# Attention over twelve heads: TensorE's program without a loop, and two pieces of side work moved in time

### What does this kernel compute?

```python
pos = jnp.arange(Sx)
ids = jnp.clip(pos[:, None] - pos[None, :], -(MAX_LEN - 1), MAX_LEN - 1) + (MAX_LEN - 1)
pos_k = (rel_table @ Wpk + bpk)[ids].reshape(Sx, Sx, H, D)
pos_q = (rel_table @ Wpq + bpq)[ids].reshape(Sx, Sx, H, D)
scores = jnp.einsum('bhid,bhjd->bhij', q, k)
scores = scores + jnp.einsum('bhid,ijhd->bhij', q, pos_k)
scores = scores + jnp.einsum('ijhd,bhjd->bhij', pos_q, k)
scores = scores / math.sqrt(D * 3.0)
attn = jax.nn.softmax(scores, axis=-1)
out = jnp.einsum('bhij,bhjd->bhid', attn, v)
out = out.transpose(0, 2, 1, 3).reshape(Bx, Sx, EMB)
return out @ Wo + bo
```

### What was edited?

- TensorE's step list is written out for all heads; the other engines keep their loops. The jump of ACT's and DVE's loops moves from step 36 to step 48 of a head, because `LEAD` is now 128 - 80.
- The 20 chunks of each half go to steps 6 to 31 of it, in three of every four steps; the step left out is the one in which TensorE sums values.
- Key biases are made 80 steps ahead instead of 64 (`UL`, `AHEAD`). The first 80 units are made ahead of the first score, two beside each of the chunks 0 to 15. SyncE writes group t + 8 in tick t, and reads group t in the same tick instead of three ticks later.

```diff
--- before.py
+++ after.py
@@ -757,10 +757,13 @@
     SB, XR, TB_, PR, OB = 3, 4, 2, 8, 2
     PS = IB // 2 * UB
     CP = 20
-    CHUNK0 = 12
+    CHUNK0 = 6
+    CHUNKS = [s for s in range(CHUNK0, PS) if s % 4]
     GH = UH // UG
+    AHEAD = 8
+    UL = UH + AHEAD * UG
     LATE = 48
-    READ = 3
+    assert len(CHUNKS) == CP
     BP = 6 * P
     PAIR = (0, B * BP + 2 * P)
     ZERO = B * BP
@@ -839,19 +842,25 @@
         def last_head(h):
             return isinstance(h, int) and h == H - 1
 
-        TURN, OUT, OVER = 3, 9, UH + 32
-        LEAD = 36
+        TURN, OUT, OVER = 3, 9, UH + 34
+        LEAD = 2 * UH - UL
         STEPS = UH + LEAD
 
-        def heads(engine, step):
+        def heads(engine, step, unrolled=False):
 
             for s in range(LEAD):
                 step([(0, s)])
-            with nc.Fori(0, H - 2, engines=[engine.engine], hint_back_edge=True) as h:
+            def turn(h):
                 for s in range(LEAD, LEAD + UH):
                     step([(h, s)] if s < UH else [(h, s), (h + 1, s - UH)])
-            for s in range(LEAD, LEAD + UH):
-                step([(H - 2, s)] if s < UH else [(H - 2, s), (H - 1, s - UH)])
+
+            if unrolled:
+                for h in range(H - 2):
+                    turn(h)
+            else:
+                with nc.Fori(0, H - 2, engines=[engine.engine], hint_back_edge=True) as h:
+                    turn(h)
+            turn(H - 2)
             for s in range(LEAD, STEPS):
                 step([(H - 1, s)])
 
@@ -859,14 +868,18 @@
 
             if s >= UH:
                 return None
-            pair, c = 1 - s // PS, s % PS - CHUNK0
-            if not 0 <= c < CP or (pair == 0 and last_head(h)):
+            pair = 1 - s // PS
+            if s % PS not in CHUNKS or (pair == 0 and last_head(h)):
                 return None
+            c = CHUNKS.index(s % PS)
             return pair, c, h * (2 * CP) + (CP + (CP if pair == 0 else 0) + c)
 
         def key_unit(h, s):
 
-            return None if s >= UH or last_head(h) else (h + 1, s)
+            if s >= UH:
+                return None
+            to, v = h + (s + UL) // UH, (s + UL) % UH
+            return None if isinstance(to, int) and to >= H else (to, v)
 
         def columns(ib):
 
@@ -921,23 +934,17 @@
                              ).then_inc(s_os, 16)
 
             def tick(h, t):
-                first, last = isinstance(h, int) and h == 0, last_head(h)
+                last = last_head(h)
+                to, g = h + (t + GH + AHEAD) // GH, (t + AHEAD) % GH
+                if not (isinstance(to, int) and to >= H):
+                    sp.wait_ge(s_uc, to * UH + UG * (g + 1))
+                    sp.sem_inc(s_go, 1)
+                    write_key_bias(g)
                 if not last:
-                    sp.wait_ge(s_uc, h * UH + (UH + UG * (t + 1)))
+                    sp.wait_ge(s_sum, h * UH + (UG * (t + 1) + SB))
                     sp.sem_inc(s_go, 1)
-                    write_key_bias(t)
-                if t < READ and not first:
-                    g = GH - READ + t
-                    sp.wait_ge(s_sum, h * UH + SB)
-                    sp.sem_inc(s_go, 1)
-                    sp.wait_ge(s_uw[g % UR], h * (16 * GH // UR) + 16 * (g // UR + 1))
-                    read_key_bias(g)
-                elif t >= READ and not last:
-                    g = t - READ
-                    sp.wait_ge(s_sum, h * UH + (UG * (g + 1) + SB))
-                    sp.sem_inc(s_go, 1)
-                    sp.wait_ge(s_uw[g % UR], h * (16 * GH // UR) + 16 * (GH // UR + g // UR + 1))
-                    read_key_bias(g)
+                    sp.wait_ge(s_uw[t % UR], h * (16 * GH // UR) + 16 * (GH // UR + t // UR + 1))
+                    read_key_bias(t)
                 if t in (12, 20, 28):
                     store(h, (t - 12) // 8)
                 if t == 6 and not last:
@@ -960,7 +967,7 @@
                     store(h, IB - 1)
                 if t == 9:
                     load_sums(h)
-                if t == 21:
+                if t == 19:
                     store_inverses(h)
 
             TURNED = 22
@@ -968,18 +975,17 @@
                 sp.sem_inc(s_od[i], 16)
             sp.sem_inc(s_os, 16)
             load_g(0, 0)
-            for g in range(GH):
+            for g in range(GH + AHEAD):
                 sp.wait_ge(s_ua, g + 1)
                 sp.wait_ge(s_ud, g + 1)
-                write_key_bias(g)
-                if g >= READ:
-                    sp.wait_ge(s_uw[(g - READ) % UR], 16 * ((g - READ) // UR + 1))
-                    read_key_bias(g - READ)
+                if g == GH:
+                    sp.wait_ge(s_kb[0], 16 * GH // 2)
+                write_key_bias(g % GH)
+                if 3 <= g < GH + 3:
+                    sp.wait_ge(s_uw[(g - 3) % UR], 16 * ((g - 3) // UR + 1))
+                    read_key_bias(g - 3)
                 if g == GH // 2:
                     load_g(0, 1)
-            for g in range(GH - READ, GH):
-                sp.wait_ge(s_uw[g % UR], 16 * (g // UR + 1))
-                read_key_bias(g)
             for t in range(TURNED):
                 tick(0, t)
             with nc.Fori(0, H - 2, engines=[sp.engine], hint_back_edge=True) as h:
@@ -1015,7 +1021,7 @@
             with nc.Fori(0, H - 1, engines=[pool.engine], hint_back_edge=True) as h:
                 for s in range(UH):
                     shift(h, s)
-                    if s == PS + 2:
+                    if s == PS:
                         pool.wait_ge(s_ts, h * (16 * 2 * 3) + 16 * 2 * 3)
                         pool.wait_ge(s_bias, h * (2 * CP) + 2 * CP)
                         pool.sem_inc(s_tb, 1)
@@ -1052,10 +1058,10 @@
         def _(act):
             act.sem_inc(s_ex, TB_)
             act.sem_inc(s_ov, 1)
-            act.sem_inc(s_uc, UH)
-
-            for v in range(0, UH, 2):
-                cols = columns(v // UB)
+            act.sem_inc(s_uc, UL)
+
+            for v in range(0, UL, 2):
+                cols = columns(v % UH // UB)
                 act.wait_ge(s_u, v + 1)
                 if v >= UR * UG:
                     act.wait_ge(s_uw[v // UG % UR], 16 * (v // UG // UR))
@@ -1106,8 +1112,8 @@
             dve.wait_ge(s_z, 3)
             dve.wait_ge(s_kb[0], 16 * GH // 2)
             for c in range(CP):
-                if c % 2 == 0 and LATE + c < UH:
-                    copy_key_bias(LATE + c + 1)
+                if LATE + 2 * c < UL:
+                    copy_key_bias(LATE + 2 * c + 1)
                 add_bias(c, 0, c)
 
             def step(at):
@@ -1218,17 +1224,17 @@
                 s_free, tile = (s_ua, SC) if v % 2 == 0 else (s_ud, TU)
                 if v >= 4:
                     pe.wait_ge(s_free, v // 2 - 1)
-                key_bias(tile[:, v // 2 % 2], 0, v).then_inc(s_u, 1)
+                key_bias(tile[:, v // 2 % 2], v // UH, v % UH).then_inc(s_u, 1)
 
             for v in range(LATE):
                 first_key_bias(v)
             for c in range(CP):
-                if c % 2 == 0 and LATE + c < UH:
-                    first_key_bias(LATE + c)
-                    first_key_bias(LATE + c + 1)
+                if LATE + 2 * c < UL:
+                    first_key_bias(LATE + 2 * c)
+                    first_key_bias(LATE + 2 * c + 1)
                 bias(c, 0, c)
-            pe.wait_ge(s_ua, UH // 2)
-            pe.wait_ge(s_ud, UH // 2)
+            pe.wait_ge(s_ua, UL // 2)
+            pe.wait_ge(s_ud, UL // 2)
 
             def step(at):
                 for h, s in at:
@@ -1253,7 +1259,7 @@
                     if (s - OUT + 1) % 4 == 0 and 0 <= q < UH // 4:
                         sum_values(h, q)
 
-            heads(pe, step)
+            heads(pe, step, unrolled=True)
 
 
 def residual_block(nc, dram, keep):
```

### What does the profiler show before the change?

The page is one execution under the profiler, slowest core; times in us unless marked ns, Lnnn a source line. Parts: engine busy times, 40 slices in busy tenths (PEclk is TensorE's granted clock), DMA queues, the critical chain, the costliest instruction groups (busy, mean ns, idle before and its releaser), DMA issues. The chain is left out here.

```text
span 1833.8 us, 53640 instructions
## 1 busy us (share of the span) xinstructions
PE 1462.9 (80%) x17336; PEld 1114.4 (61%) x17336; DVE 1195.8 (65%) x3132; ACT 917.5 (50%) x1758; POOL 987.9 (54%) x1092
## 2 busy tenths in 40 slices
PE   5000434499989898998989898998989999597996
PEld 3000211277768686876868687776868777474666
DVE  1699873476767576775767676775757767455543
ACT  0000363176666565666666666675766754322330
POOL 7756131066656565665656566665657667701220
PEclk9999855599999999999999999999999999855777
DMA  2100079979888888998888898888888971120005
GB/s 48 35 0 1 6 206 324 306 252 310 264 293 268 258 281 273 291 286 267 277 278 265 274 295 287 276 271 292 265 270 286 306 249 41 38 56 8 1 0 181
DMA packets 269471, 375.20 MB, mean 205 GB/s; under 512 B 28316, under 2 KB 213668, under 8 KB 264542
## 3 DMA queue, kind: packets, MB, share of 16 engines
q1 hardware_dynamic: 267234, 371.19, 63.6%
q0 software_dynamic: 2048, 1.18, 0.5%
HBM read 175.00 MB, written 197.22 MB: 203 GB/s over the span
## 5 line engine op out<-in xcount | busy, mean ns | idle before, releaser
L1011 POOL TENSOR_TENSOR X<-X,mx 128x512 f32<-128x512 f32 x768 | 791.2, 1041 | 500.1 <-DVE mx L1140 499.2
L1072 ACT ACTIVATE UK<-UP 128x384 f32<-128x384 f32 (+1 forms) x704 | 383.0, 544 | 392.5 <-PE UP L1163 390.7
L1078 ACT ACTIVATE PT<-TU 128x512 f32<-128x512 f32 x768 | 457.8, 596 | 51.4 <-PE TU L1200 48.0
L1200 PE MATMUL TU<-ident,X 128*128 128x128 f32 x3072 | 472.2, 276 | 1.8 <-POOL X L1011 1.5
L1200 PEld LDWEIGHTS TU<-ident,X 128*128 128x128 f32 x3072 | 381.8, 142 | 43.8 <-issue 6.3
L1102 DVE TENSOR_TENSOR XQ<-BI,XQ 128x512 f32<-128x512 f32 x480 | 332.0, 692 | 82.2 <-PE BI L1175 47.3
L1140 DVE CUSTOM_DVE_ANT_0 X<-SC,XQ 128x512 f32<-128x512 f32 x384 | 261.6, 686 | 183.2 <-PE SC L1191 181.4
L1191 PE MATMUL SC<-FX,gB 96*128 96x256 bf16 (+2 forms) x1536 | 306.0, 281 | 56.6 <-issue 46.7
L1140 DVE CUSTOM_DVE_ANT_1 X<-SC,XQ 128x512 f32<-128x512 f32 x384 | 263.3, 687 | 121.5 <-PE SC L1191 112.7
L1175 PE MATMUL BI<-FX,TT 96*128 96x64 bf16 (+1 forms) x4608 | 301.7, 220 | 28.0 <-DVE XQ L1102 25.3
L1175 PEld LDWEIGHTS BI<-FX,TT 96*128 96x128 bf16 x4608 | 238.6, 107 | 89.7 <-DVE XQ L1102 66.1
(11 more groups left out here) (227 smaller groups left out, 1126.0 us busy)
## 6 DMA issues: line engine op xcount, KB each, us to landing
ubD_scratch<-UK SPq DMA_DIRECT2D x192, 512.0 KB, 6.6
ubD_scratch<-UK SPq DMA_DIRECT2D x192, 384.0 KB, 4.8
XQ<-ubD_scratch SPq DMA_DIRECT2D x192, 384.0 KB, 6.6
XQ<-ubD_scratch SPq DMA_DIRECT2D x192, 256.0 KB, 4.8
gB<-gD_scratch SPq DMA_DIRECT2D x96, 192.0 KB
gB<-gD_scratch SPq DMA_DIRECT2D x96, 128.0 KB
gD_scratch<-gparts SPq DMA_DIRECT2D x48, 192.0 KB, 2.9
gB<-gD_scratch SPq DMA_DIRECT2D x96, 64.0 KB
```

Source lines behind the costliest of these rows:

```text
L1011: pool.tensor_tensor(X[:, s % XR, :], X[:, s % XR, :], mx[:, s % XR:s % XR + 1].to_broadcast([P, S]), ALU.subtract).then_inc(s_sh, 1)
L1072: act.activation(UK[:, v // UG % UR, v % UG, cols], UP[:, cols], ACT.Copy).then_inc(s_uc, 1)
L1078: act.activation(PT[:, u % PR, :], TU[:, u % TB_, :], ACT.Exp, scale=SCALE).then_inc(s_ex, 1)
L1200: mm = pe.transpose(TU[:, u % TB_, jb * P:(jb + 1) * P], X[:, u % XR, jb * P:(jb + 1) * P], ident[:])
```

### How long did it take before?

| | before |
|---|---|
| time, median of 3 (lowest to highest) | 1840.27 us (1839.59 to 1842.67) |
| the profiled execution's own time | 1835.62 us |
| its span | 1833.8 us |
| busy PE, PEld | 1462.9 us (80%), 1114.4 us (61%) |
| busy DVE, ACT, POOL | 1195.8 us (65%), 917.5 us (50%), 987.9 us (54%) |
| DMA | 375.20 MB, mean 205 GB/s |

### Did it help?

New time over old: 0.957, so faster.

| | before | after |
|---|---|---|
| time, median of 4 each | 1839.93 us (1819.92 to 1842.67) | 1762.22 us (1739.68 to 1764.37) |
| span of the profiled execution | 1833.8 us | 1762.1 us |

The kernel became faster by 77.7 us: the ratio is 0.957, with a 95% interval from 0.947 to 0.968. The forecast was 55 us, 1785 us, with a range that ended at 1766 us.

A forecast was written before the change was run, and what follows sets the result against it. The prediction took TensorE to bound the attention stage, almost without gaps while other engines wait. Jumps 46.7 + clock 13.5 + key-bias units 4 - start 8 = 56 us saved, giving 1785 us, between 1766 and 1812.

The forecast's parts named there:

- The stops: Attention stage, TensorE's loop over heads: matmuls stand still 5.2 us on average at nine jumps; all 46.7 us were to go.
- the lower clock behind them: Steps after each of TensorE's nine stops: 3.68 us against 2.18 us later, 1.5 us nine times, 13.5 us gained.
- The jumps of the other engines: DVE, ACT and SyncE loops: if their jumps take as long as TensorE's, the stop stays, 1848 us; slower 0.05.
- The places of the chunks: Steps of each head: spreading the bias chunks moves work between steps without removing any; put at zero.
- The start: Ahead of the first scores: transfers are the limit, eight more writes of 384 KB, 3.1 MB at 382 GB/s, cost 8 us.
- The last head but one: Sixteen key-bias units leave its steps, about 0.25 us each, a gain of 4 us.

### Why was the prediction right on the jumps and too low on the sum?

The main cause of the result is TensorE's loop jump. With the program written out and nothing else changed, the nine heads that held a jump took 877.3 instead of 940.1 us, 62.8 us or 7.0 us a jump; with the loop put back into the finished kernel, nine stops of TensorE, 45.8 us together, were there again and the nine heads took 922.1 instead of 865.3 us, 56.8 us or 6.3 us a jump.

- **The stops, 46.7 us by the trace, and 13.5 us for the lower clock behind them: right.** The forecast of 60.2 us lies between the two measurements, 56.8 and 62.8 us. The stop has no semaphore behind it, the other engines resume right after TensorE, and the time between 612 and 632 us around one jump had a mean granted clock of 0.83; over the nine heads it was 0.97 with the loop and 1.00 without. That a jump makes the engine fetch its program anew is what the Trainium skill says in Runtime: NRT & Kernel Launch, Instruction fetch mechanics: prefetch is sequential, and a taken branch to a target outside the current window has to wait for it. The trace agrees: the nine stops at the jumps are the only ones that "issue" ended before TensorE's matmuls in the attention of the kernel before, they went with the loop, and in each of the nine one packet of 16 KB of the page's kind "instruction" was moved on queue q8 (outside the stops one came about every 8 us), here in the stop from 615.58 to 621.24 us:

```profile
q8 instruction: 1, 0.02, 1.0%
```

- **The jumps of the other engines, feared as the way to a slower kernel: they cost nothing that is seen.** With TensorE written out, no wait of its matmuls is ended by "issue", although DVE, ACT, POOL and SyncE still loop. DVE stood still once, from 1422.9 to 1429.2 us, in its straight program behind the loop, not at a jump; ACT once, for 3.2 us, in the kernel with TensorE written out alone, also behind its loop.
- **The places of the chunks, put at zero: this step failed.** The argument was that moving work between steps removes none. But a step lasts as long as its busiest engine, and that differs from step to step. A head in which TensorE waits for nothing took 96.5 us with chunks in consecutive steps and TensorE written out (ten chunks of a head in steps with value sums), 96.8 us with chunks in three of four steps and twelve of them in steps with value sums, and 95.0 us with none there: 1.4 us for ten chunks and 1.8 us for twelve, 0.14 to 0.15 us a chunk. With consecutive chunks and key biases 80 steps ahead the shortest heads took 97.7 us, 0.6 us of it a wait; why they are not at 96.5 us has not been isolated.

The matmuls of the kernel before show it, four steps with a chunk in each; BI is a chunk, OV the value sums, SC the scores, and the bracket behind a DVE row is how long DVE waited and for what:

```profile
1432.10 0.40 PE L1191 MATMUL SC<-FX,gB 96*128 96x384 bf16 x2
...
1433.07 0.62 PE L1175 MATMUL BI<-FX,TT 96*128 96x64 bf16 x8
...
1433.62 1.08 PE L1212 MATMUL OV<-PT,FZ 128*32 128x128 f32 x32
...
1434.63 0.39 PE L1191 MATMUL SC<-FX,gB 96*128 96x384 bf16 x2
1435.24 0.69 DVE L1140 CUSTOM_DVE_ANT_0 X<-SC,XQ 128x512 f32<-128x512 f32 x1 [0.82 <-PE SC L1191]
...
1435.96 0.40 PE L1191 MATMUL SC<-FX,gB 96*128 96x384 bf16 x2
...
1437.37 0.40 PE L1191 MATMUL SC<-FX,gB 96*128 96x384 bf16 x2
```

And in the kernel after, a step with OV and no BI:

```profile
661.69 0.40 PE L1197 MATMUL SC<-FX,gB 96*128 96x256 bf16 x2
662.67 1.08 PE L1218 MATMUL OV<-PT,FZ 128*32 128x128 f32 x32
663.69 0.39 PE L1197 MATMUL SC<-FX,gB 96*128 96x256 bf16 x2
```

From score to score, a step with a chunk and sums takes 2.53 us (1432.10 to 1434.63), one with sums alone 2.00 us (661.69 to 663.69): TensorE shows no wait in either, so the chunk's 0.53 us are added in full, while DVE waits. A step with a chunk but no sums takes 1.41 us (1435.96 to 1437.37). There DVE is the engine that is nearly full: its addition for the chunk and its operation on the scores take 0.69 and 0.68 us, here in the kernel before:

```profile
744.49 0.69 DVE L1102 TENSOR_TENSOR XQ<-BI,XQ 128x512 f32<-128x512 f32 x1
...
745.10 0.68 DVE L1140 CUSTOM_DVE_ANT_0 X<-SC,XQ 128x512 f32<-128x512 f32 x1
```

A step without chunk and sums takes 1.08 us, or 0.89 us right behind a step with sums (630.56 to 631.45 us in the kernel before); here from score to score in the kernel before:

```profile
737.82 0.38 PE L1191 MATMUL SC<-FX,gB 96*128 96x384 bf16 x2
...
738.90 0.38 PE L1191 MATMUL SC<-FX,gB 96*128 96x384 bf16 x2
```

So a chunk put there adds only 0.3 to 0.5 us, against 0.53 us in a step with sums, and each chunk that moves saves 0.1 to 0.2 us by these rows. The undisturbed heads, with 0.14 to 0.15 us a chunk, agree with that.

- **How much of it arrived.** Over nine heads 1.4 us each are 13 us beyond the 62.8; the two traces of the finished kernel show 12.0 and 5.1 us (877.28 to 865.32 and to 872.21). The medians, taken against the kernel before beside each, put it at 15 to 21 us (77.7 and 79.2 us gained against 58.3 us with the program written out alone, or 62.8 us without that kernel's slowest execution), with executions of one kernel that scatter by as much. So the sign and the size in an undisturbed head are shown, the net gain only roughly. TensorE's waits for gB (the query-side tables that SyncE loads for each block of queries) in the nine heads, with TensorE written out alone, in the first and in the second trace of the finished kernel:

```profile
PE SC L1197 <- DMA gB<-gD_scratch: 8.0, 12, 1.8
...
PE SC L1197 <- DMA gB<-gD_scratch: 5.4, 5, 1.7
...
PE SC L1197 <- DMA gB<-gD_scratch: 9.7, 8, 2.1
```

They are there without the new chunk places too. The second trace of the finished kernel is 6.9 us longer than the first, of which 4.3 us are these waits. The DMA engines were busy 92% in these heads, against 87% before. Whether their rate or the order of SyncE's queue makes gB late was not tried and stays open; the heads' length does not decide it, since with consecutive chunks and heads of 97.7 us or more TensorE waited 12.3 us, and with chunks beside the sums and heads of 96.8 us no more than 2.1 us.

- **The start, charged with 8 us for eight more writes, on the ground that transfers are the limit there: the limit was right, the size half of that.** The first subtraction came 4.05 us later. The first chunk started no later than before (333.63 against 333.84 us), so nothing was lost or hidden in TensorE's wait ahead of it, 16.62 us before and 14.95 us after. The time went between the first chunk and the first score, 26.0 us before and 30.2 us after. The first scores of the kernel before and of the kernel after:

```profile
359.80 0.59 PE L1191 MATMUL SC<-FX,gB 96*128 96x256 bf16 x2
...
363.85 0.59 PE L1197 MATMUL SC<-FX,gB 96*128 96x256 bf16 x2
```

From chunk to chunk it took 1.4 us before; in the kernel after it took 2.0 us (344.27 to 346.27 us) once DVE's copies of the key biases had to wait until earlier writes had left the tile. This wait, from 342 to 364 us, and the kernel's stretch from 360 to 366 us:

```profile
DVE UK L1102 <- DMA ubD_scratch<-UK: 5.5, 8, 0.9
...
360.00:366.00 6.00, 3.71 (x55) 2.33 (x56) 3.51 (x7) 0.60 (x1) 0.25 (x1) 0.50 1.06 388
```

So the last transfers did not hold the scores up: they still ran at 388 GB/s when the scores had begun. The charge of all 8 us took them all to be ahead of the scores.

- **The last head but one, credited with 4 us for sixteen key-bias units fewer: the traces do not show it there.** Head 10, which lost the units, took 4.5 us more, and head 11, which had none in either kernel, 5.5 us less. DVE's one stop explains most of both: it fell into head 11 before (3.7 us, ending at 1506.6 us) and into the end of head 10 after (6.3 us). The two heads together became 1.0 us shorter in the first trace of the finished kernel and 4.4 us in the second. What the sixteen units alone are worth has not been isolated.

Added up in the traces, the forecast of 56 us became 71.7 us by 12.0 us for the chunk places (put at 0), 2.6 us more for the jumps and 4 us less for the start, against 3 us that the last two heads did not give; head 0 and the part behind head 11 cancel. That the errors at the start and in the last heads nearly cancel is luck. The time, 77.7 us less by the medians, passed the low end of the range, 1766 us, by 4 us; without the chunk places, even at the 5.1 us of the second trace, it would have stayed inside.

### What carries over to other kernels?

Where the busiest engine stops with no semaphore behind it, and all others resume right after it, count such stops and add the steps at the lower clock behind them: that price, 6.7 us a jump by the forecast here, came back as 6.3 to 7.0 us when the loop went. Moving work between steps is not free of effect because the totals stay: write down which engine fills each kind of step, and put the extra work where that engine isn't the one it uses. And judge such a move by heads without waits: here the waits for gB, 0 to 12 us over nine heads, were as large as its gain and hid it in the times.

### What did the runs show of the hardware?

- Straight code is not wholly free of such stops: in each of the eight traces, the two with TensorE's loop among them, DVE stood still once for 3.7 to 6.3 us, ended by "issue", in the straight code behind its loop. So this stop does not come from writing out TensorE's program. In the kernel after the wait is this row, between 1395 and 1445 us:

```profile
DVE X L1146 <- issue: 6.3, 1, 6.3
```

- TensorE, whose program for the heads is now straight, showed no such stop. The Trainium skill (Runtime: NRT & Kernel Launch, Instruction fetch mechanics) calls the crossing of a block of the program mostly hidden, which agrees with TensorE here; whether DVE's stop is such a crossing the traces do not show. With the loop put back, TensorE's straight program behind the loop had one stop of 2.1 us.
- The packets of kind "instruction" point to why the other engines' jumps may be free. There are two queues of them, q8 and q14. Only the count on q8 changed when TensorE's program was written out (156 packets and 2.56 MB before, 136 packets and 2.23 MB with that change alone and in the kernel after; q14 has 33 in each), so q8 seems to carry TensorE's program and q14 that of others. In the kernel after q8 moved packets all through the loops, from 490 to 1400 us, and q14 none; q14 began again as the loops ended, with three packets during DVE's stop from 1422.86 to 1429.19 us. The first row is that of the loops, the second that of the stop:

```profile
q8 instruction: 102, 1.67, 0.8%
...
q14 instruction: 3, 0.02, 1.4%
```

That fits loops that are jumped back without fetching, where TensorE's had to fetch at every jump. It is a reading of the counts; no run changed the size of a loop.
- Writing out did not add instruction traffic: by the counts above q8 moved less than before.
